# Attention in a two-layer network on one core: gate sums broadcast by DMA instead of spread by TensorE, and new sequences of work on every engine

## The chip, the cores and the metric

The kernel runs on one core of one Trainium2 chip. The metric is device time in microseconds (us), the median of several executions. The core's engines work side by side and wait for each other by semaphores: TensorE (PE in the profile; its weight loads are PEld), VectorE (DVE), ScalarE (ACT), GpSimd (POOL) and SyncE (SP), which here only issues DMAs.

## The reference

The network has two layers of experts and a mixer each, in the order experts, Mamba-like mixer, experts, experts, attention, experts. The change touches the attention alone (8 sequences of 512 tokens, 128 features, 8 groups of key and value, 2 query heads in each group):

```python
log_g = jax.nn.log_sigmoid(6.906768 + qkvg[..., QKV:])
q = _rope(q); k = _rope(k)
log_G = jnp.repeat(jnp.cumsum(log_g, axis=1), r, axis=2).transpose(0, 2, 1)
s = jnp.einsum('bthd,bshd->bhts', q, k) * scale
logits = DEG * jnp.log(jnp.abs(s) + 1e-30) + log_G[:, :, :, None] - log_G[:, :, None, :]
logits = jnp.where(mask, logits, -jnp.inf)          # mask: s <= t
a = jnp.exp(logits - max)                           # so a ~ s**2 * exp(G_t - G_s)
num = jnp.einsum('bhts,bshd->bthd', a, v); den = sum(a)
y = num / (den + 1e-06)                             # then a norm over d, and @ w_proj
```

Since `DEG` is 2, the kernel forms `(s * decay) ** 2` with `decay = exp((G_t - G_s) / 2)`, and needs one table `decay` of all later tokens t against earlier tokens s for each group of each sequence.

## The kernel before

`whole_net` runs the stages one after the other, each as blocks of five engine programs written out by hand. The attention is `power_attention`: first `gate_sums`, which adds up the log gates, then `attend`.

A "head" h in the code is one group of one sequence: 64 in all (8 sequences times 8 groups), each with its two query heads. A head's work is a chain over the engines:

- `project` (PE, L1650): q, k and v of 512 tokens into `p_ps`; `rope` and `add_qk` (DVE, L1459, L1460, L1466) turn q and k; `turn_qk` (PE, L1658, L1661) transposes them back into `p_ps`, and `keep_qk` (ACT, L1603, L1606) keeps them as `q_t` and `k_t`.
- `spread` (PE, L1669) brings the head's gate sums into all partitions of `g_ps`: a bf16 matmul of a selecting matrix with `gate_all`, in which each sum stands as three bf16 parts. `decay_off` (ACT, L1587, three Exp) forms the blocks off the diagonal, `mask` (PE, L1674) adds -1e30 above the diagonal of the diagonal blocks, and `decay_diagonal` (ACT, L1596, four Exp) forms these. There is one `decay` table.
- `score` (PE, L1692) in three parts x (512 columns of each query head), y (384 and 128) and z (256), where z goes to the banks of x; `weigh` (DVE, L1476) multiplies each part by `decay` into `a`; `square` (ACT, L1573) squares it in place.
- `largest` (DVE, L1486, L1489, L1491), `turn_top` (PE, L1719) and `read_top` (DVE, L1496) find the largest weight of each token; `value` (PE, L1707) multiplies by v; `keep_o` (ACT), `turn_o` (PE, L1725) and `divide` (DVE, L1503 to L1510) give y; `square_y` (ACT, L1617), `sum_squares` (DVE, L1516) and three POOL operations (L1552 adding epsilon, L1554 the power -0.5, L1559 the product) normalise it; `turn_y` (PE, L1733, into `g_ps` as well) and `keep_y` (ACT, L1622) turn it.
- every two heads `output_group` (PE, L1743) multiplies by `w_proj` into the bank that `value` uses, and `add_group` (DVE, L1523) adds the result to the stream.

All eight PSUM banks are taken. What stands in the loop of each engine's program is its order: an engine never takes a later instruction ahead of one that waits. Semaphores with counts (`Tally`) tie the engines together. PE's loop has one sequence for even heads and one for odd heads; DVE, ACT and POOL have one sequence for each head. SP has nothing to do in this block but to clear used semaphores.

Of the kernel before, what the change touches and what calls it, by code (L numbers as in the profile page):

```python
# [1224 lines left out]
def power_attention(net, held, xt_all, gate):  # L1225

    with ExitStack() as ctx:
        neg_gate_all = net.sbuf("pa_neg_gate_all", [P, NT, KV], F32, ctx)
        gate_all = net.sbuf("pa_gate_all", [GATE_ROWS, B * S], BF16, ctx)
        gate_sums(net, held, gate, neg_gate_all, gate_all)
        attend(net, held, xt_all, neg_gate_all, gate_all)


class AttentionWeights:


    def __init__(self, net, ctx):
# [9 lines left out]
        self.select = sb("select", [GATE_ROWS, KV, P])  # L1254
        self.select_b = net.sbuf("pa_select_b", [GATE_ROWS, KV, P], BF16, ctx)
        self.ident_b = net.sbuf("pa_ident_b", [P, P], BF16, ctx)
        self.mask_b = net.sbuf("pa_mask_b", [P, P], BF16, ctx)
# [6 lines left out]
                 (self.rope_c, "rope_c"), (self.rope_s, "rope_s"), (self.select, "select")]  # L1264
# [4 lines left out]
def gate_sums(net, held, gate, neg_gate_all, gate_all):  # L1269

    nc = net.nc
    with ExitStack() as ctx:
# [18 lines left out]
        tabled, w_scaled, rebased = (net.sem(f"pg_{n}", ctx) for n in ("tabled", "w_scaled", "rebased"))  # L1291
        w_g, w_proj, mask_b = held.w_g, held.w_proj, held.mask_b
        with nc.Block() as block:  # L1293
            @block.sync
            def _(sp):
                net.clear_retired(sp)

            @block.gpsimd
            def _(pool):
# [5 lines left out]
                link(pool.memset(parts[:, :, :], 0.0))  # L1305
                for u in range(2):
# [3 lines left out]
                pool.memset(mask_b[:, :], 0.0).then_inc(tabled, 1)  # L1310
                pool.wait_ge(tabled, 1)

                pool.affine_select(out=mask_b[:, :], in_=mask_b[:, :], compare_op=ALU.is_ge, fill=MASKED,
                                   base=0, pattern=[[1, P]], channel_multiplier=-1).then_inc(tabled, 1)

            @block.scalar
            def _(act):
# [4 lines left out]
                for b in range(B):  # L1322
                    act.wait_ge(row_turned, b + 1)
                    act.activation(gate_all[:, b * S:(b + 1) * S], row_ps[b % 2][:, :], ACT.Copy).then_inc(row_kept, 1)

            @block.vector
            def _(dve):
                link = Chain(dve, step)
                dve.wait_ge(made, 4)
# [7 lines left out]
                dve.tensor_copy(held.select_b[:, :, :], held.select[:, :, :])  # L1337
                dve.tensor_copy(held.ident_b[:, :], net.ident[:, :])
# [25 lines left out]
            def _(pe):  # L1364
# [10 lines left out]
                pe.wait_ge(made, 4)  # L1375
# [6 lines left out]
                for b in range(B):  # L1382
                    if b >= 2:
                        pe.wait_ge(row_kept, b - 1)
                    for t in range(TB):
                        last = pe.transpose(row_ps[b % 2][:, t * P:(t + 1) * P], parts[:, b * TB + t, :], net.ident[:, :])
# [3 lines left out]
def attend(net, held, xt_all, neg_gate_all, gate_all):  # L1390
# [16 lines left out]
    def group(h):  # L1407

        return there(h) and h % OUT_GROUP == 0

    with ExitStack() as ctx:
# [7 lines left out]
        decay = sb("decay", [P, SCORE_W])  # L1419
# [19 lines left out]
        select_b, ident_b, mask_b, v = held.select_b, held.ident_b, held.mask_b, held.v  # L1439
        minus_half, head_eps = held.minus_half, held.head_eps  # L1440

        names = ("projected rope_ab qk_added v_ready q_turned k_turned q_ready k_ready spread decay_off masked decay_ready "
# [3 lines left out]
        c = {n: Tally(net.sem(f"pa_{n}", ctx)) for n in names.split()}  # L1446

        with nc.Block() as block:
            @block.sync
            def _(sp):  # L1450
                net.clear_retired(sp)

            @block.vector
            def _(dve):
                def rope(h):

                    c["projected"].wait(dve, h + 1)
                    pairs = lambda ap: ap.rearrange("p t (h two) -> p t h two", two=2)
                    dve.tensor_tensor(rope_a[:, :, :], p_ps[:, :, 0:ROPE_W], rope_c[:, :, :], ALU.mult)  # L1459
# [3 lines left out]
                def add_qk(h):  # L1463
                    c["rope_ab"].wait(dve, h + 1)
                    c["k_turned"].wait(dve, h)
                    c["qk_added"].by(dve.tensor_tensor(qk[:, :, :], rope_a[:, :, :], rope_b[:, :, :], ALU.add))  # L1466

                def weigh(h, part):
# [3 lines left out]
                    if part == "x":  # L1472
# [5 lines left out]
                        in1=decay[:, at:at + width].unsqueeze(1).broadcast_to([P, RATIO, width]),  # L1478
                        op0=ALU.add, op1=ALU.mult))

                def largest(h):

                    block_row = lambda i: a[:, :, block_at(i, i):block_at(i, i) + (TB - i) * P]
                    c["top_turned"].wait(dve, h)
                    c["squared_y"].wait(dve, h + 1)
# [39 lines left out]
                for h in range(-1, heads + 2):  # L1525
                    if there(h + 1):
                        rope(h + 1)
# [420 lines left out]
```

## Time and profile before

| what | value |
|---|---|
| median of 3 runs (lowest, highest) | 1860.29 us (1856.07, 1860.47) |
| the profiled execution: its own time, its span | 1856.25 us, 1854.4 us |
| busy over the span: PE, DVE, ACT, POOL | 79%, 68%, 58%, 35% |
| `gate_sums`, from its first instruction | about 841.2 to 864.7 us of the span |
| `attend`, to the end of its last addition | 864.9 to 1675.8 us |

The attention is 45% of the span. The span is the time from the first to the last instruction; the run's own time is 1.9 us longer. An engine's busy time counts overlapping instructions once, so that the sum of durations in a group can be larger than the time the engine gives to it; a start-to-start distance in the timeline tells what a piece costs its engine.

### The profile page before, as it was taken

What the parts mean: (1) busy time and instruction counts of PE and PEld (TensorE: products, weight loads), DVE (VectorE), ACT (ScalarE), POOL (GpSimd) and SP (SyncE); (2) the same over time, 40 slices, a digit from 0 to 9 for tenths busy, and PEclk for the clock granted to TensorE, in tenths of its full rate; (3) what the DMA queues carried; (4) which work ended last, traced back from release to release, by engine and by line L of the source; (5) the groups of instructions that cost most, each with busy time, mean ns of one, the idle gap of its engine ahead of it and who ended that gap; (6) DMA issues with size and microseconds to landing.
All of it is one profiled execution on the core that took longest, in us unless ns stands there. A gap on an engine that the chain in (4) does not pass through costs nothing. (4 is left out here: it accounts for less than half of the span.)

```text
span 1854.4 us, 29762 instructions
## 1 busy us (share of the span) xinstructions
PE 1470.8 (79%) x9556; PEld 1070.6 (58%) x9556; DVE 1260.0 (68%) x2690; ACT 1073.6 (58%) x2666; POOL 651.0 (35%) x650
## 2 busy tenths in 40 slices
PE   3699648946994237946999999999999999985790
PEld 3599613446994227934556555555555555555790
DVE  5665368566553765553888888888888888875541
ACT  5366456563663334633676667667776667654460
POOL 0387374004863725260112222222212222220526
PEclk8699869976997557956999999999999999995895
DMA  6122421011221232210000000000000000001223
GB/s 207 36 69 75 149 53 26 1 52 35 72 74 47 74 99 59 57 47 1 1 1 1 1 1 1 1 1 1 1 1 1 1 1 1 1 1 46 57 57 91
DMA packets 74792, 69.48 MB, mean 37 GB/s; under 512 B 12192, under 2 KB 66992, under 8 KB 74384
## 3 DMA queue, kind: packets, MB, share of 16 engines
q1 hardware_dynamic: 61456, 40.55, 7.1%
q0 software_dynamic: 13184, 27.03, 6.0%
q8 instruction: 80, 1.31, 0.3%
q14 instruction: 72, 0.59, 0.1%
HBM read 42.63 MB, written 24.90 MB: 36 GB/s over the span
## 5 line engine op out<-in xcount | busy, mean ns | idle before, releaser
L622 POOL DMA_INDIRECT m_xg<-xn_rows,m_row_of x220 | 246.3, 1119 | 399.2 <-POOLq L457 299.4
L666 ACT ACTIVATE m_hid<-m_h_ps,m_wb 128x128 f32<-128x128 f32 x880 | 251.8, 369 | 127.7 <-PE m_h_ps L692 127.1
L640 DVE COPY m_wb<-l_experts 128x1156 f32 x220 | 178.9, 815 | 163.8 <-DVE m_ys L652 150.1
L692 PE MATMUL m_h_ps<-m_xg_t,m_wb 128*128 128x128 f32 x1760 | 239.2, 280 | 0.3
L1573 ACT ACTIVATE pa_a<-pa_a 128x1024 f32<-128x1024 f32 (+1 forms) x192 | 175.6, 915 | 102.5 <-DVE pa_a L1476 100.2
L700 PE MATMUL m_y_ps<-m_wb,m_hid 128*128 128x128 f32 x1760 | 233.7, 276 | 1.4 <-ACT m_hid L666 1.4
L1552 POOL TENSOR_TENSOR pa_y_rstd<-pa_sq_sum,pa_head_eps 128x8 f32<-128x8 f32 x64 | 12.9, 201 | 629.8 <-DVE pa_sq_sum L1516 629.8
L1476 DVE SCALAR_TENSOR_TENSOR pa_a<-pa_s_ps,pa_decay 128x1024 f32<-128x1024 f32 (+1 forms) x192 | 196.9, 1039 | 43.9 <-PE pa_o_ps L1707 25.2
L692 PEld LDWEIGHTS m_h_ps<-m_xg_t,m_wb 128*128 128x128 f32 x1760 | 220.7, 197 | 0.9 <-issue 0.9
L700 PEld LDWEIGHTS m_y_ps<-m_wb,m_hid 128*128 128x128 f32 x1760 | 215.1, 193 | 2.1 <-ACT m_hid L666 2.1
L1692 PE MATMUL pa_s_ps<-pa_q_t,pa_k_t 64*128 64x512 f32 (+3 forms) x1024 | 191.5, 472 | 0.9 <-ACT pa_k_t L1606 0.9
L1707 PE MATMUL pa_o_ps<-pa_a,pa_v 128*64 128x512 f32 (+3 forms) x1024 | 181.3, 454 | 1.0 <-DVE stream L1523 1.0
L1650 PE MATMUL pa_p_ps<-pa_w_group,pa_xt_all 128*128 128x256 f32 x512 | 125.6, 389 | 0.9 <-PEq L1293 0.9
L1692 PEld LDWEIGHTS pa_s_ps<-pa_q_t,pa_k_t 64*128 64x128 f32 x1024 | 83.5, 187 | 63.2 <-issue 45.6
L1094 POOL DMA_INDIRECT m_yl<-y_slots,m_slot_of x96 | 93.4, 973 | 72.9 <-issue 28.6
L660 ACT ACTIVATE m_xg_t<-m_gt_ps 128x128 f32<-128x128 f32 x220 | 64.6, 294 | 91.6 <-PE m_gt_ps L685 91.6
L1496 DVE TENSOR_REDUCE pa_top_row<-pa_s_ps 128x8 f32<-128x1024 f32 x64 | 78.4, 1225 | 56.2 <-PE pa_s_ps L1719 56.2
L1554 POOL TENSOR_TENSOR pa_y_rstd<-pa_y_rstd,pa_minus_half 128x8 f32<-128x8 f32 x64 | 104.8, 1637 | 5.0
L1650 PEld LDWEIGHTS pa_p_ps<-pa_w_group,pa_xt_all 128*128 128x128 f32 x512 | 93.0, 192 | 15.4 <-issue 1.4
L1707 PEld LDWEIGHTS pa_o_ps<-pa_a,pa_v 128*64 128x64 f32 x1024 | 54.5, 135 | 76.1 <-issue 76.1
L652 DVE TENSOR_TENSOR m_ys<-m_y_ps,m_wb 128x128 f32<-128x128 f32 x220 | 63.6, 289 | 50.7 <-PE m_y_ps L700 41.6
L1194 PE MATMUL m_cm_t_ps<-ident,m_cm_xn 128*128 128x128 f32 x64 | 17.8, 433 | 100.0 <-ACT m_cm_xn L236 100.0
(272 smaller groups left out, 2819.4 us busy)
## 6 DMA issues: line engine op xcount, KB each, us to landing
y_slots<-m_ys SPq DMA_DIRECT2D x220, 64.0 KB, 1.5
l_experts<-in_l_experts_dram SPq DMA_DIRECT2D x2, 4624.0 KB, 15.4
xn_rows<-m_nm_xn SPq DMA_DIRECT2D x24, 256.0 KB, 2.3
m_xg<-xn_rows,m_row_of POOLq DMA_INDIRECT x220
stream<-in_x_dram SPq DMA_DIRECT2D x8, 256.0 KB, 4.5
m_yl<-y_slots,m_slot_of POOLq DMA_INDIRECT x128, 2.5
xn_rows<-m_cm_xn SPq DMA_DIRECT2D x8, 256.0 KB, 2.2
out_dram<-stream SPq DMA_DIRECT2D x8, 256.0 KB, 2.4
```

What stands on the lines that cost most here:

```text
L622: pool.indirect_dma_start(xg[j % R][:, :], None, net.xn_rows, bass.IndirectOffsetOnAxis(ap=row_of[:, j:j + 1], axis=0)).then_inc(gathered[ ...
L640: c["w_ready"].by(dve.tensor_copy(wb[j % W_RING][:, :], flat(experts.weights[:, bass.ds(e, 1), :])))
L666: last = act.activation(hid[j % 2][:, k, :], h_ps[j % 2][:, k, :], ACT.Gelu, bias=wb[j % W_RING][:, B1_AT + k:B1_AT + k + 1])
L692: last = pe.matmul(h_ps[j % 2][:, k, :], wb[j % W_RING][:, k * P:(k + 1) * P], xg_t[j % 2][:, :], start=True, stop=True, skip_group_check= ...
L700: last = pe.matmul(y_ps[j % 2][:, 0:D], hid[j % 2][:, k, :], wb[j % W_RING][:, W2_AT + k * D:W2_AT + (k + 1) * D], start=k == 0, stop=k == ...
L1094: pool.indirect_dma_start(yl[u][:, k * TB + t, :], None, net.y_slots, bass.IndirectOffsetOnAxis(ap=slot_of[:, k, b * TB + t:b * TB + t + 1 ...
L1476: c[f"weighed_{part}"].by(dve.scalar_tensor_tensor(out=a[:, :, at:at + width], in0=pair_of[part][:, :, 0:width], scalar=SCORE_SCALE * SCOR ...
L1554: c["rstd_ready"].by(pool.tensor_tensor(y_rstd[:, :], y_rstd[:, :], minus_half[:, :], ALU.pow))
L1573: c[f"squared_{part}"].by(act.activation(cols, cols, ACT.Square))
L1650: last = pe.matmul(p_ps[:, t, :], xt_all[:, at:at + P], w_g[:, g, :], start=True, stop=True, skip_group_check=True)
L1692: last = pe.matmul(pair_of[part][:, u, to:to + (TB - i) * P], k_t[half, i * P:(i + 1) * P], q_t[half, i * P:], start=True, stop=True, skip ...
L1707: last = pe.matmul(o_ps[u * HD:(u + 1) * HD, i * P:], v[h % 2][:, i, :], a[:, u, at:at + (TB - i) * P], start=i == 0, stop=i == 2, skip_gr ...
```

## The change

`gate_sums` no longer splits the sums into three bf16 parts (ten DVE instructions and a memset of `parts` on POOL are gone). PE transposes the f32 sums themselves, ACT copies them to `gate_t`, and SP stores each sequence's eight rows in DRAM (`gate_rows`). In `attend`, SP loads for each head one row of 512 sums into all 128 partitions (`gate_row`, a ring of four, 256 KB each). ACT forms the whole decay table from there with four Exp (512, 384, 256 and 128 columns), into one of two `decay` tables; POOL then sets what lies above the diagonal to zero with two `affine_select`. `spread` and `mask` leave PE, and with them the wait of `turn_y` on the decay (both used `g_ps`).

All four engine programs are written as one loop over pairs of heads, in another order. PE scores a part earlier and `turn_q` and `turn_k` are separate; on DVE `rope` stands ahead of `read_top` and `weigh` z of the odd head behind its y; on ACT `make_decay` runs for a head later.

```diff
 def gate_sums(...)
+                for b in range(B):                                             # SP
+                    sp.wait_ge(row_kept, b + 1)
+                    sp.dma_start(gate_rows[:, b * S:(b + 1) * S], gate_t[:, b * S:(b + 1) * S]).then_inc(gate_stored, 16)
...
-                link(pool.memset(parts[:, :, :], 0.0))
...
-                link(dve.tensor_copy(rest[:, :, :], sums[:, :, :]))
-                for z in range(GATE_PARTS):
-                    part = parts[:, :, z * GATE_PART:z * GATE_PART + KV]
-                    link(dve.tensor_copy(part_b[:, :, :], rest[:, :, :]))
-                    link(dve.tensor_copy(part, part_b[:, :, :]))
-                    link(dve.tensor_tensor(rest[:, :, :], rest[:, :, :], part, ALU.subtract))
...
 def attend(...)
-        decay = sb("decay", [P, SCORE_W])
+        gate_row = [sb(f"gate_row{u}", [P, S]) for u in range(GATE_RING)]
+        decay = [sb(f"decay{u}", [P, SCORE_W]) for u in range(2)]
...
+                sp.wait_ge(gate_stored, 16 * B)
+                for h in range(heads):
+                    b, g = divmod(h, KV)
+                    c["decay_made"].wait(sp, h + 1 - GATE_RING)
+                    sp.dma_start(gate_row[h % GATE_RING][:, :], gate_rows[g:g + 1, b * S:(b + 1) * S].broadcast_to([P, S])
+                                 ).then_inc(gate_loaded[h % GATE_RING], 16)
...
+                def mask_diagonal(h):
+                    c["decay_made"].wait(pool, h + 1)
+                    rows = decay[h % 2]
+                    for both in (rows[:, 0:2 * S].rearrange("p (z w) -> p z w", z=2)[:, :, 0:P],
+                                 rows[:, SCORE_AT[3]:SCORE_AT[3] + 2 * P].rearrange("p (z w) -> p z w", z=2)):
+                        last = pool.affine_select(out=both, in_=both, compare_op=ALU.is_ge, fill=0.0, base=0,
+                                                  pattern=[[0, 2], [1, P]], channel_multiplier=-1)
+                    c["decay_ready"].by(last)
...
-                for h in range(heads):
-                    norm_factor(h)
-                    normalise(h)
+                for h in range(-4, heads + 1, 2):
+                    if there(h - 1):
+                        power(h - 1)
+                        normalise(h - 1)
+                    if there(h):
+                        add_eps(h)
+                    if there(h + 2):
+                        mask_diagonal(h + 2)
+                    if there(h):
+                        power(h)
+                    if there(h + 3):
+                        mask_diagonal(h + 3)
+                    if there(h):
+                        normalise(h)
+                    if there(h + 1):
+                        add_eps(h + 1)
...
+                def make_decay(h):
+                    b, g = divmod(h, KV)
+                    act.wait_ge(gate_loaded[h % GATE_RING], 16 * (h // GATE_RING + 1))
+                    c["weighed_z"].wait(act, h - 1)
+                    for i in range(TB):
+                        at = block_at(i, i)
+                        last = act.activation(decay[h % 2][:, at:at + (TB - i) * P], gate_row[h % GATE_RING][:, i * P:],
+                                              ACT.Exp, bias=neg_gate_all[:, b * TB + i, g:g + 1], scale=0.5)
+                    c["decay_made"].by(last)
```

On PE, in the middle of the attention before, an even head ran so, from its values of blocks 0 and 1 (`pa_o_ps<-pa_a,pa_v`) to the transposes of the largest weights (`pa_s_ps<-ident,pa_a`); `pa_g_ps` rows are `spread` and `mask`, `pa_p_ps<-ident,pa_qk` rows transpose the next head's q and k:

```order
L1707 MATMUL pa_o_ps<-pa_a,pa_v 64x512 x2
L1707 MATMUL pa_o_ps<-pa_a,pa_v 64x384 x2
L1669 MATMUL pa_g_ps<-pa_gate_all,pa_select_b 128x512
L1707 MATMUL pa_o_ps<-pa_a,pa_v 64x128 x2
L1658 MATMUL pa_p_ps<-ident,pa_qk 128x128 x4
L1661 MATMUL pa_p_ps<-ident,pa_qk 64x128 x4
L1707 MATMUL pa_o_ps<-pa_a,pa_v 64x256 x2
L1674 MATMUL pa_g_ps<-pa_mask_b,pa_ident_b 128x512
L1719 MATMUL pa_s_ps<-ident,pa_a 128x128
```

The same stretch of PE's program now, from the score z of an even head (`pa_s_ps<-pa_q_t,pa_k_t`) over the transposes of the next head's q and k, `turn_y` (`pa_g_ps<-ident,pa_y`), the values and the projection of the head after next to the transposes of the largest weights:

```order
L1737 MATMUL pa_s_ps<-pa_q_t,pa_k_t 128x256 x2
L1711 MATMUL pa_p_ps<-ident,pa_qk 128x128 x4
L1718 MATMUL pa_p_ps<-ident,pa_qk 64x128 x4
L1777 MATMUL pa_g_ps<-ident,pa_y 128x128 x4
L1752 MATMUL pa_o_ps<-pa_a,pa_v 64x512 x2
L1752 MATMUL pa_o_ps<-pa_a,pa_v 64x128 x2
L1752 MATMUL pa_o_ps<-pa_a,pa_v 64x384 x2
L1703 MATMUL pa_p_ps<-pa_w_group,pa_xt_all 128x256 x4
L1764 MATMUL pa_s_ps<-ident,pa_a 128x128
```

The transposes of the next head's q and k have moved ahead of the values, `project` between the values and the largest weights, and the two rows of `spread` and `mask` are gone.

On ACT, one head before, from the first Exp of its decay to the copy of the next head's v; the rows `pa_a<-pa_a` are `square` of x and y:

```order
L1587 ACTIVATE pa_decay<-pa_g_ps,pa_neg_gate_all 128x384
L1587 ACTIVATE pa_decay<-pa_g_ps,pa_neg_gate_all 128x256
L1587 ACTIVATE pa_decay<-pa_g_ps,pa_neg_gate_all 128x128
L1603 ACTIVATE pa_q_t<-pa_p_ps 128x512
L1606 ACTIVATE pa_k_t<-pa_p_ps 64x512 x2
L1596 ACTIVATE pa_decay<-pa_g_ps,pa_neg_gate_all 128x128 x4
L1612 ACTIVATE pa_o_t<-pa_o_ps 128x512
L1573 ACTIVATE pa_a<-pa_a 128x2x512 x2
L1622 ACTIVATE pa_y_t<-pa_g_ps 128x512
L1617 ACTIVATE pa_y_sq<-pa_y 128x512
L1578 ACTIVATE pa_v<-pa_p_ps 128x4x63
```

ACT's program now, from the squares of y and z of an odd head to its decay work for a later odd head and the squares of x and y of the next even head:

```order
L1613 ACTIVATE pa_a<-pa_a 128x2x256
L1651 ACTIVATE pa_y_sq<-pa_y 128x512
L1618 ACTIVATE pa_v<-pa_p_ps 128x4x63
L1646 ACTIVATE pa_o_t<-pa_o_ps 128x512
L1627 ACTIVATE pa_decay<-pa_gate_row,pa_neg_gate_all 128x512
L1627 ACTIVATE pa_decay<-pa_gate_row,pa_neg_gate_all 128x384
L1627 ACTIVATE pa_decay<-pa_gate_row,pa_neg_gate_all 128x256
L1627 ACTIVATE pa_decay<-pa_gate_row,pa_neg_gate_all 128x128
L1613 ACTIVATE pa_a<-pa_a 128x2x512 x2
L1640 ACTIVATE pa_k_t<-pa_p_ps 64x512 x2
L1634 ACTIVATE pa_q_t<-pa_p_ps 128x512
L1613 ACTIVATE pa_a<-pa_a 128x2x256
```

The decay of the odd head now comes behind `keep_o` of the head two before it, it is one run of four Exp instead of two runs of seven, and k and q are kept only after the squares of x and y.

## Rows read from the trace of the kernel before

**Rows 1.** 63 heads: window, its length; busy PE, PEld, DVE, ACT, POOL; PE's clock.

```profile
875.46:1649.47 774.01, 757.40 (x4627) 451.15 (x4626) 665.77 (x908) 538.98 (x1068) 177.33 (x185) 1.00 0.00 1
```

**Rows 2.** Timeline of PE over one pair of heads: start, length (us), work.

```profile
1249.29 0.70 PE L1692 MATMUL pa_s_ps<-pa_q_t,pa_k_t 64*128 64x256 f32 x4
...
1250.51 1.73 PE L1707 MATMUL pa_o_ps<-pa_a,pa_v 128*64 128x512 f32 x8
1252.17 0.39 PE L1669 MATMUL pa_g_ps<-pa_gate_all,pa_select_b 96*128 96x512 bf16 x1
1252.48 0.44 PE L1707 MATMUL pa_o_ps<-pa_a,pa_v 128*64 128x128 f32 x4
...
1253.91 0.65 PE L1707 MATMUL pa_o_ps<-pa_a,pa_v 128*64 128x256 f32 x4
1254.50 0.39 PE L1674 MATMUL pa_g_ps<-pa_mask_b,pa_ident_b 128*128 128x512 bf16 x1
1254.95 0.33 PE L1719 MATMUL pa_s_ps<-ident,pa_a 128*128 128x128 f32 x1
...
1257.64 1.14 PE L1692 MATMUL pa_s_ps<-pa_q_t,pa_k_t 64*128 64x384 f32 x8
1258.71 1.99 PE L1650 MATMUL pa_p_ps<-pa_w_group,pa_xt_all 128*128 128x256 f32 x8
1260.54 0.60 PE L1733 MATMUL pa_g_ps<-ident,pa_y 128*128 128x128 f32 x4
...
1263.71 0.38 PE L1669 MATMUL pa_g_ps<-pa_gate_all,pa_select_b 96*128 96x512 bf16 x1
1264.42 0.63 PE L1658 MATMUL pa_p_ps<-ident,pa_qk 128*128 128x128 f32 x4 [0.33 <-DVE pa_qk L1466]
...
1273.81 0.49 PE L1692 MATMUL pa_s_ps<-pa_q_t,pa_k_t 64*128 64x256 f32 x2
```

**Rows 3.** Timeline of DVE in the same pair.

```profile
1261.00 0.95 DVE L1459 TENSOR_TENSOR pa_rope_a<-pa_p_ps,pa_rope_c 128x768 f32<-128x768 f32 x1
1261.87 0.95 DVE L1460 TENSOR_TENSOR pa_rope_b<-pa_p_ps,pa_rope_s 128x768 f32<-128x768 f32 x1
...
1264.19 0.68 DVE L1523 TENSOR_TENSOR stream<-stream,pa_o_ps 128x512 f32<-128x512 f32 x1
...
1266.92 0.67 DVE L1516 TENSOR_REDUCE pa_sq_sum<-pa_y_sq 128x8 f32<-128x504 f32 x1
1268.67 1.22 DVE L1496 TENSOR_REDUCE pa_top_row<-pa_s_ps 128x8 f32<-128x1024 f32 x1 [1.09 <-PE pa_s_ps L1719]
1270.71 2.35 DVE L1476 SCALAR_TENSOR_TENSOR pa_a<-pa_s_ps,pa_decay 128x1024 f32<-128x1024 f32 x2 [0.81 <-PE pa_o_ps L1707]
```

**Rows 4.** Timeline of ACT in the same pair.

```profile
1264.13 1.20 ACT L1587 ACTIVATE pa_decay<-pa_g_ps,pa_neg_gate_all 128x384 f32<-128x384 f32 x3
...
1265.70 1.19 ACT L1606 ACTIVATE pa_k_t<-pa_p_ps 64x512 f32<-64x512 f32 x2
```

**Rows 5.** Timeline of POOL in the same pair.

```profile
1255.56 0.20 POOL L1552 TENSOR_TENSOR pa_y_rstd<-pa_sq_sum,pa_head_eps 128x8 f32<-128x8 f32 x1 [9.38 <-DVE pa_sq_sum L1516]
1255.84 1.64 POOL L1554 TENSOR_TENSOR pa_y_rstd<-pa_y_rstd,pa_minus_half 128x8 f32<-128x8 f32 x1
1257.55 1.04 POOL L1559 TENSOR_TENSOR pa_y<-pa_y,pa_y_rstd 128x512 f32<-128x512 f32 x1
```

**Rows 6.** POOL's groups by cost: busy us, mean ns of one.

```profile
L613 POOL TENSOR_SCALAR m_norm_w<-m_norm_w 128x256 f32<-128x256 f32 x2 | 2.6, 1286 | 0.1
L1302 POOL TENSOR_SCALAR_AFFINE_SELECT pg_up_to<-pg_ones 128x128 f32<-128x128 f32 x1 | 0.3, 292 | 0.1
```

**Rows 7.** The line of `add_qk`: lengths in ns, least, median, most.

```profile
L1466 DVE TENSOR_TENSOR pa_qk<-pa_rope_a,pa_rope_b x64: 944/946/958, 868.8 to 1644.1; 128x768 f32<-128x768 f32 x64
```

**Rows 8.** PE turns the gate sums (timeline); a 256 KB load (DMA issues).

```profile
857.45 6.59 PE L1386 MATMUL pg_row_ps<-ident,pg_parts 128*96 128x128 f32 x32 [5.48 <-DVEq L1358]
stream<-in_x_dram SPq DMA_DIRECT2D x8, 256.0 KB, 4.5
```

More of the change, by code:

```diff
@@ L1534, in _ @@
                     if there(h):
[L1535 removed]
+                        add_qk(h)
                     if there(h - 1):
[L1537 to L1544 removed]
+                        weigh(h - 1, "x")
+                    if there(h - 2):
+                        divide(h - 2)
@@ L1622, in keep_y @@
                     c["y_copied"].by(act.activation(y_t[h % 4][:, :], g_ps[:, :], ACT.Copy))
-                for h in range(-1, heads + 2):
+                for h in range(-4, heads + 2, 2):
                     if there(h):
-                        square(h, "x")
-                        square(h, "y")
+                        square(h, "z")
                     if there(h - 2):
@@ L1735, in turn_y, with output_group @@
                     c["y_turned"].by(last)
-                def output_group(first, h):
+                def output_group(first):
                     c["y_copied"].wait(pe, first + OUT_GROUP)
-                    c["y_raw"].wait(pe, min(h, heads))
+                    c["y_raw"].wait(pe, min(first + OUT_GROUP + 1, heads))
                     for k in range(OUT_GROUP):
@@ L1746, in output_group @@
                     c["group_ready"].by(last)
-                for h in range(-1, heads + 2):
+                for h in range(-2, heads + 4, 2):
+                    if there(h - 1):
+                        score(h - 1, "y")
+                    if there(h):
+                        turn_q(h)
+                    if there(h - 1):
+                        score(h - 1, "z")
+                    if there(h):
+                        turn_k(h)
+                    if there(h - 4):
+                        output_group(h - 4)
+                    if there(h + 1):
+                        project(h + 1)
+                    if there(h - 1):
+                        value(h - 1, (0, 1, 3))
+                        turn_top(h - 1)
+                        value(h - 1, (2,))
+                    if there(h):
+                        score(h, "x")
+                    if there(h - 1):
+                        turn_o(h - 1)
@@ new lines, in _ @@
+                        score(h, "z")
+                    if there(h + 1):
+                        turn_q(h + 1)
+                        turn_k(h + 1)
+                    if there(h - 2):
+                        turn_y(h - 2)
+                    if there(h):
+                        value(h, (0, 3, 1))
+                    if there(h + 2):
+                        project(h + 2)
+                    if there(h):
+                        turn_top(h)
+                        value(h, (2,))
@@ L1803, in program @@
+                    if there(h + 1):
+                        score(h + 1, "x")
+                    if there(h):
+                        turn_o(h)
+                    if there(h - 1):
+                        turn_y(h - 1)
 def program(nc, dram, out, stages):
```

269 lines of the change are left out of this document (115 added, 154 removed).

## The prediction

> **What bounds the kernel now.** I read the windows by stage first. From the first weighing of scores to that of the last head, 63 heads take 774.01 us, PE is busy for 757.40 of them at its full clock (1.00, the 2.4 GHz level) and DVE for 665.77 [rows 1]. So PE is the engine to look at, and DVE stands 14% below the window. A busy PE isn't yet a full one, though, since the ends of matmuls are modelled. So I went on to the timeline of one pair of heads and took distances from start to start. From the score z of one even head to that of the next even head, 1249.29 to 1273.81, a pair takes 24.52 us [rows 2]. Nearly every piece of PE in it starts a steady distance after the one ahead; the places where PE stands are those around `spread` and `mask`: the first `spread` takes 0.31 us (1252.17 to 1252.48), the second 0.71 (1263.71 to 1264.42), with a wait for `add_qk` in it, and `mask` 0.45 (1254.50 to 1254.95), with the wait for the largest weights behind it [rows 2]. PE's queue sets the pace, and an instruction that leaves it gives its time back, if nothing else is late in its place.
>
> **What the change takes from PE.** Two spreads and two masks in a pair: 0.31 + 0.71 + 0.45 by the rows, and the second mask, which stands between values with no wait, at the bare 0.31 of a bf16 matmul of the same 512 columns. That is 1.78 us. What is left of PE's pair, 24.52 - 1.78 = 22.74 us, is work that the change only reorders. The transposes, scores, values and projections are the same in number and shape.
>
> **What it puts elsewhere.** Let E be an even head, O the odd head after it, O' the odd head before it.
>
> ACT makes four Exp for seven. Three took 1.20 us and a pass of 512 columns 0.6 (two copies of k took 1.19) [rows 4], so a decay table costs 1.8 us. ACT had slack (538.98 of 774.01 busy [rows 1]) and gains some.
>
> POOL gets two `affine_select` of 256 columns for each head. Before shows none of this size. One of 128 columns took 0.29 [rows 6]; so 0.29 to 0.58 for one. I take 0.45, as part of the 0.29 doesn't grow with the columns. An unlike operation of 256 columns took 1.29 [rows 6]; I keep that as the far bound.
>
> DMA: one load of 256 KB for each head. A load of this size took 4.5 us [rows 8], and the ring lets it start as soon as the decay of four heads earlier is made, three heads (over 30 us) ahead of its use. SP has nothing else in its queue but clearing semaphores, which nobody in this block waits for. I cost the loads at nothing; without the ring it would be up to 4.5 us a head.
>
> **New waits, in PE's order.** I walked one pair, E and O', through the new sequences with the distances of the rows.
>
> First, score z of E waits for the weighing of x of E. Both follow from the end of `output_group`. On PE stand `project` 1.83, values 1.66 + 0.44 + 0.59, the block from the transposes of the largest weights to `turn_o` 2.69 (1254.95 to 1257.64) and score y 1.07: 8.28 us [rows 2]. On DVE, which can't add the group to the stream before PE has made it, stand `add_group` to the third `largest` 3.3 to 3.4 (1264.19 to 1267.59, five instructions), two halves of `rope` and `add_qk` at 0.87 each, `read_top` 1.14 and the weighing 1.2 [rows 3]: 8.3 us, and some 0.15 for two releases. So PE waits about 0.2 us.
>
> Second, `turn_y` of O' waits for POOL. From score z of E, PE needs 1.22 (score z and `turn_y`, to 1250.51), 0.99 (q and k of O: 1252.48 to 1253.91, less 0.44 for the value ahead), 2.10, 1.83, 2.69 and 0.59, together 9.42 us, to come there [rows 2]. The other way round: weighing y until 1.1, on ACT the square of y 1.1, k and q 1.8, square z 0.6, `keep_y` 0.6 and `square_y` 0.6 [rows 4], `sum_squares` 0.67 on DVE [rows 3], and on POOL 3.03 (1255.56 to 1258.59) [rows 5]: 9.5 to 9.6. PE waits 0 to 0.2 us; I take 0.1.
>
> Third, `turn_y` of E waits for `normalise` of E, and in POOL's queue the mask of the head after next stands ahead of that. Its decay is made only behind `keep_o` of O. From the last value of O on, ACT needs 0.6 + 1.8, POOL twice the select's price x and 1.04 [rows 4, 5], with releases 3.6 + 2x; PE meanwhile has 1.7 (the block of 2.69 less eight transposes, about 1.0), 1.07, the 0.2 of the first wait, 0.6 and 0.99, or 4.6 us of its own [rows 2]. The wait is 2x - 1.0: nothing for x = 0.45, 0.16 at 0.58. I take 0.05.
>
> The pair then takes 22.74 + 0.2 + 0.1 + 0.05 = 23.1 us, 1.42 less than before. Over 63 heads, 31.5 pairs, this is 44.7 us.
>
> **The two ends.** Before, PE stood 5.48 us until DVE had split the sums into three parts [rows 8]; most of this wait goes. Against it, the sums now make a way through DRAM: a store and a load in a row, up to twice 4.5 us, of which the first head's projection and turning hide a part (875.46 - 864.98 = 10.5 us pass before the first weighing). ACT makes the first decay ahead of the copy of v, so that what comes late there is late for all. Between -5.5 and +3.5 us; I take -1.
>
> **Sum.** 44.7 + 1 = 45.7 us off. The profiled execution took 1856.25 us (span 1854.4); that gives 1810.5. The median of the runs shown, 1860.29, lies 4.0 higher. I forecast **1812 us**, between 1810.5 and 1814.5.
>
> **Rivals.**
>
> *PE alone decides.* The three waits don't appear, ACT and DVE being ahead by overlap (neighbours on DVE overlap by 0.08: 0.95 long, 0.87 apart [rows 3]), and the start gains its full 5 us. Then a pair takes 22.74, 56 us less, and the time is about 1795. For it: each wait is small against what the rows can tell. Against it: three engines must keep up at 97% of PE's pace.
>
> *The selects are dear, and it ends slower.* All in one place: two masks ahead of `normalise` in POOL's queue, and behind it `turn_y` of E, which holds up PE's values. The wait is 2x - 1.0. At the 1.29 us of the far bound it is 1.6, the pair takes 24.6 to 24.7, and the time is about 1860, as before. At the price of POOL's power, 1.64 [rows 5], it is 2.3, the pair 25.3, and the time about 1880. It decides from x = 1.2 on. Against it: the 0.29 for 128 columns. For it: nothing of this size and stride has run.
>
> *POOL and DVE get in each other's way.* POOL works in the pair for twice 2.9 us and four selects, some 7.6 us, and DVE's `add_qk` and `largest`, which read two tiles of SBUF, for about 6 of 23. In my walk the power of E ends 0.4 us before `add_qk` on the chain to the weighing of x. If one held the other up there, with half of 1.64 us on average, a pair would take 23.9 and the time would be about 1836; the whole 1.64 in each pair gives 24.7, as before. `add_qk` never took more than 0.958 us, median 0.946 [rows 7], but before POOL worked beside `read_top` and the weighing alone, 1255.56 to 1258.59 [rows 5], so that this row doesn't test it. The Trainium skill (SBUF — State Buffer, section "Who interferes with whom") speaks for this rival: a DVE instruction with two SBUF inputs and a GpSimd instruction that reads SBUF exclude each other, and the later one waits for the whole of the earlier. By that rule the collisions that my walk nearly has become certain as soon as POOL runs half a microsecond later; by the row alone they cost nothing.
>
> *Waits that the walk doesn't see*, from orders that fit only on average: up to 24.2 a pair, 1846.
>
> That the removed matmuls were hidden anyway I rule out: with DVE idle for 108 of 774 us and ACT for 235 [rows 1], nothing else could have set the pace.
>
> **Chances.** Forecast, 1797 to 1826: 0.55. PE alone: 0.11. Collisions or unseen waits, 1826 to 1850: 0.17. As before, by dear selects or whole collisions: 0.06. Slower by either: 0.11. The range that leaves out about 2 in 10 is 1795 to 1846; the forecast's own is 1800 to 1824. A measurement of this kernel can tell about 0.3%, 5.6 us. Faster by more: 0.82; within: 0.07; slower: 0.11.
>
> **What would show it.** In the steady part, a pair of 23.1 us from score z to score z of even heads, no PE row on `pa_g_ps` but `turn_y`, PE waits of 0.1 to 0.3 us at score z and at `turn_y`. The selects near 0.45 us. `add_qk` still at 0.946. No wait of ACT for DMA but at the first heads, and the first weighing some 1 us earlier. It would be wrong if `turn_y` waited over 1 us for POOL, if `add_qk` or `largest` had grown, or if PE waited at `project` for q and k, which ACT now keeps behind two squares.

## The result and the profile after

The changed kernel takes 1801.84 us (1801.50 to 1802.09), before 1858.73 in the same comparison: a ratio of 0.969, with a 95% interval of 0.968 to 0.9705. It is faster, inside the range and 10 us below the forecast. The profiled execution took 1801.5 us, its span 1799.8.

The window from the first weighing to that of the last head, to be read beside [rows 1]: length; busy PE, PEld, DVE, ACT, POOL with their instructions; PE's clock, DMA share, GB/s.

```profile
877.18:1597.60 720.42, 701.31 (x4485) 442.60 (x4486) 659.62 (x906) 503.33 (x878) 226.33 (x312) 1.00 0.08 23
```

63 heads take 720.42 us for 774.01, so a pair takes 22.87 for 24.57, at the same full clock. This is 53.6 of the 54.6 us that the span lost. At the ends, the stretch from the first instruction on the gate sums to the first weighing grew by 0.54, the tail behind the last head shrank by 2.8, and the stages ahead took 1.2 us more.

PE over one pair, from score z to score z of even heads, to be read beside [rows 2]:

```profile
1199.86 0.70 PE L1737 MATMUL pa_s_ps<-pa_q_t,pa_k_t 64*128 64x256 f32 x4 [0.31 <-DVE pa_a L1466]
...
1200.99 0.60 PE L1718 MATMUL pa_p_ps<-ident,pa_qk 128*64 128x128 f32 x4
1201.48 0.66 PE L1777 MATMUL pa_g_ps<-ident,pa_y 128*128 128x128 f32 x4
1202.07 1.94 PE L1752 MATMUL pa_o_ps<-pa_a,pa_v 128*64 128x512 f32 x12
1203.94 1.99 PE L1703 MATMUL pa_p_ps<-pa_w_group,pa_xt_all 128*128 128x256 f32 x8
...
1208.38 0.66 PE L1770 MATMUL pa_o_ps<-ident,pa_o_t 128*128 128x128 f32 x4
1209.20 0.66 PE L1777 MATMUL pa_g_ps<-ident,pa_y 128*128 128x128 f32 x4 [0.16 <-POOL pa_y L1586]
1209.79 1.14 PE L1737 MATMUL pa_s_ps<-pa_q_t,pa_k_t 64*128 64x384 f32 x8
...
1222.77 0.70 PE L1737 MATMUL pa_s_ps<-pa_q_t,pa_k_t 64*128 64x256 f32 x4 [0.32 <-DVE pa_a L1466]
```

The `pa_g_ps` rows are `turn_y` alone. Two waits are left, at score z for DVE and at `turn_y` of the odd head for POOL. The rows mark 0.31 and 0.16. From start to start it is a little more: `turn_y` begins 0.82 after `turn_o`, and 0.49 where nothing is late (1200.99 to 1201.48), so 0.33. Score z begins 1.45 after score y, whose own step is 1.07 (1209.79 to 1210.86), so 0.38.

The lines of the new work, as the page and POOL's groups have them:

```profile
L1627 ACT ACTIVATE pa_decay<-pa_gate_row,pa_neg_gate_all 128x512 f32<-128x512 f32 (+3 forms) x256 | 122.2, 555 | 3.3 <-DMA pa_gate_row<-pa_gate_rows 3.3
pa_gate_row<-pa_gate_rows SPq DMA_DIRECT2D x64, 256.0 KB, 3.3
L1570 POOL TENSOR_SCALAR_AFFINE_SELECT pa_decay<-pa_decay 128x256 f32<-128x256 f32 x128 | 49.1, 407 | 107.5 <-ACT pa_decay L1627 107.5
```

ACT waits for a load once, 3.3 us at the first head. A select takes 0.407 us, a decay table of four Exp 1.91 (122.2 us over 64 heads).

### The profile page after: what moved, and what is told of

Read it like the earlier page. It is cut to its first block and busy times, and to the rows that moved or that the text cites. A ratio compares the mean times of both kernels' runs of the same rounds, so it can differ in the third digit from the quotient of the medians.

```text
span 1799.8 us, 29499 instructions
## 1 busy us (share of the span) xinstructions
PE 1417.0 (79%) x9428; PEld 1060.5 (59%) x9428; DVE 1253.9 (70%) x2678; ACT 1038.3 (58%) x2474; POOL 701.4 (39%) x775
## 5 line engine op out<-in xcount | busy, mean ns | idle before, releaser
L620 POOL DMA_INDIRECT m_xg<-xn_rows,m_row_of x220 | 250.3, 1138 | 396.3 <-POOLq L455 301.1
L1737 PE MATMUL pa_s_ps<-pa_q_t,pa_k_t 64*128 64x512 f32 (+3 forms) x1024 | 189.9, 469 | 11.2 <-DVE pa_a L1466 11.2
L1613 ACT ACTIVATE pa_a<-pa_a 128x1024 f32<-128x1024 f32 (+1 forms) x192 | 171.9, 911 | 28.9 <-DVE pa_a L1466 25.8
L1577 POOL TENSOR_TENSOR pa_y_rstd<-pa_sq_sum,pa_head_eps 128x8 f32<-128x8 f32 x64 | 16.5, 258 | 424.8 <-DVE pa_sq_sum L1509 424.8
L1752 PE MATMUL pa_o_ps<-pa_a,pa_v 128*64 128x512 f32 (+3 forms) x1024 | 166.2, 445 | 1.0 <-DVE stream L1516 1.0
L1627 ACT ACTIVATE pa_decay<-pa_gate_row,pa_neg_gate_all 128x512 f32<-128x512 f32 (+3 forms) x256 | 122.2, 555 | 3.3 <-DMA pa_gate_row<-pa_gate_rows 3.3
L1752 PEld LDWEIGHTS pa_o_ps<-pa_a,pa_v 128*64 128x64 f32 x1024 | 60.7, 136 | 75.3 <-issue 74.7
```

Of the source, the lines that this page charges most:

```text
L620: pool.indirect_dma_start(xg[j % R][:, :], None, net.xn_rows, bass.IndirectOffsetOnAxis(ap=row_of[:, j:j + 1], axis=0)).then_inc(gathered[ ...
L1613: c[f"squared_{part}"].by(act.activation(cols, cols, ACT.Square))
L1627: last = act.activation(decay[h % 2][:, at:at + (TB - i) * P], gate_row[h % GATE_RING][:, i * P:], ACT.Exp, bias=neg_gate_all[:, b * TB + ...
L1737: last = pe.matmul(pair_of[part][:, u, to:to + (TB - i) * P], k_t[half, i * P:(i + 1) * P], q_t[half, i * P:], start=True, stop=True, skip ...
L1752: last = pe.matmul(o_ps[u * HD:(u + 1) * HD, i * P:], v[h % 2][:, i, :], a[:, u, at:at + (TB - i) * P], start=i == 0, stop=i == 2, skip_gr ...
```

## The experiments

"Pair" is, in every row, the time from the first weighing to that of the last head, over 31.5. Ratios are to the kernel before.

| run | us | ratio (95%) | pair |
|---|---|---|---|
| before / after | 1858.73 / 1801.84 | 0.969 (0.968 to 0.9705) | 24.57 / 22.87 |
| e1 four matmuls back | 1811.88 | 0.9756 (0.9741 to 0.9771) | 23.21 |
| e9 eight | 1836.47 | 0.9886 (0.9869 to 0.9902) | 24.00 |
| e2 old sequences | 1847.18 | 0.9947 (0.993 to 0.9964) | 24.41 |
| e7 e2, third largest short | 1842.48 | 0.9912 (0.9896 to 0.9927) | 24.20 |
| e10 e2, add_qk first | 1890.97 | 1.0159 (1.0137 to 1.018) | 25.89 |
| e12 e2, Exp split | 1859.21 | 1.0001 (0.9989 to 1.0012) | 24.80 |
| e3 masks tripled | 1832.01 | 0.9864 (0.9849 to 0.9879) | 23.84 |
| e5 normalise first | 1819.57 | 0.9791 (0.9778 to 0.9805) | 23.42 |
| e8 third largest short | 1795.43 | 0.9664 (0.9646 to 0.9681) | 22.69 |
| e4 ring of one | 1800.87 | 0.9683 (0.9668 to 0.9698) | 22.83 |
| e6 v first | 1798.30 | 0.9684 (0.9667 to 0.97) | 22.82 |
| e11 e6, x first | 1805.16 | 0.9706 (0.969 to 0.9722) | 23.03 |

**e1: matmuls back, in the new sequences.**

```diff
 def turn_y(h):
+    c["y_copied"].wait(pe, h)
+    for _ in range(2):
+        pe.matmul(g_ps, fill_w, fill_x, ...)    # bf16, 512 columns
     c["y_ready"].wait(pe, h + 1)
-    c["y_copied"].wait(pe, h)
```

> The changed kernel with four bf16 matmuls of 512 columns put back into PE's queue in each pair of heads: two ahead of the wait of each turn_y, with constant operands and no semaphore, so that nothing but PE's time comes back (their product is overwritten). Theory (PE's queue sets the pace, and what left it is the gain): each takes the 0.22 to 0.31 us that the removed ones took apart from their waits, 0.9 to 1.24 in a pair; the wait of 0.16 at turn_y of the even head takes up part of it, so a pair goes from 22.9 to between 23.65 and 24.15, and the time to between 1825 and 1841 us. Rival (the new sequences gave the gain, by taking waits away, and the removed matmuls stood in idle time): the time stays at about 1802 us.

Neither the theory nor the rival: 0.34 us a pair more. PE at the two places (the fillers are on `pa_fill_x`):

```profile
1203.37 0.60 PE L1722 MATMUL pa_p_ps<-ident,pa_qk 128*64 128x128 f32 x4
1203.81 0.60 PE L1780 MATMUL pa_g_ps<-pa_fill_x,pa_fill_w 128*128 128x512 bf16 x2
...
1204.77 1.94 PE L1756 MATMUL pa_o_ps<-pa_a,pa_v 128*64 128x512 f32 x12
...
1211.08 0.66 PE L1774 MATMUL pa_o_ps<-ident,pa_o_t 128*128 128x128 f32 x4
...
1212.54 1.14 PE L1741 MATMUL pa_s_ps<-pa_q_t,pa_k_t 64*128 64x384 f32 x8
```

From `turn_k` to the values it is now 1.40 for 1.08, two fillers for 0.32. From `turn_o` to score y it is 1.46 for 1.41, of which 0.33 had been the wait: 0.38 for two. So four such matmuls cost PE about 0.70 in a pair, not 1.78, and half of that was covered by the wait that was there.

**e9: eight of them.** `range(4)` for `range(2)`.

> The changed kernel with eight of the bf16 matmuls in a pair for the four of the earlier run, four ahead of each turn_y. There four cost 0.3 us a pair, less than the 0.9 to 1.24 that were expected, with two of them taking 0.43 us on PE: a part went into the wait at turn_y, a part into the ends of their neighbours. Theory (in the new sequences PE is on the chain at both places, and this cover is used up): four more cost their whole 0.86 us a pair, 1836 to 1841 us. Rival (something other than PE sets the pace in the new sequences too): about 1820 us or less.

As the theory had it, 0.79 us a pair more than e1 for 0.86. Once that cover is used up, PE's time counts one for one in the new sequences.

**e2: old sequences, without the matmuls.** The four loops are those of before, less `spread` and `mask`.

```diff
 # ACT, behind square z
-decay_off(h + 1)
+make_decay(h + 1)
 keep_q(h + 1); keep_k(h + 1)
-decay_diagonal(h + 1)
 # POOL, ahead of the norm of h - 1
+mask_diagonal(h + 1)
```

> The decay as in the changed kernel (loads by DMA, Exp from SBUF, two tables, masks on POOL), but the four sequences of work as before the change, without spread and mask; make_decay stands where the first part of the decay stood, mask_diagonal of a head ahead of POOL's work for the head before. Theory (the gain is the matmuls that left PE; the sequences only keep waits small): most of the 1.4 to 1.8 us a pair stays, 22.7 to 23.5 us a pair and 1797 to 1822 us. Rival (the sequences carry the gain, since the old ones would make PE wait for DVE and POOL as soon as PE is quicker): 24 us a pair or more, 1838 us or more. In the profile the waits of PE at score and turn_y tell which.

The rival. With PE rid of all four, a pair gets 0.16 us shorter. One pair of PE, with its waits:

```profile
1242.67 1.94 PE L1705 MATMUL pa_o_ps<-pa_a,pa_v 128*64 128x512 f32 x12
1245.08 0.63 PE L1664 MATMUL pa_p_ps<-ident,pa_qk 128*128 128x128 f32 x4 [0.47 <-DVE pa_qk L1456]
...
1246.07 0.65 PE L1705 MATMUL pa_o_ps<-pa_a,pa_v 128*64 128x256 f32 x4
1247.35 0.33 PE L1717 MATMUL pa_s_ps<-ident,pa_a 128*128 128x128 f32 x1 [0.63 <-DVE pa_top L1484]
...
1254.20 2.05 PE L1740 MATMUL pa_o_ps<-pa_w_proj,pa_y_t 128*128 128x128 f32 x16
1256.80 0.63 PE L1664 MATMUL pa_p_ps<-ident,pa_qk 128*128 128x128 f32 x4 [0.54 <-DVE pa_qk L1456]
...
1257.79 1.73 PE L1705 MATMUL pa_o_ps<-pa_a,pa_v 128*64 128x512 f32 x8
1259.51 0.33 PE L1717 MATMUL pa_s_ps<-ident,pa_a 128*128 128x128 f32 x1
```

Where three of the four matmuls stood, PE now stands: 1.64 us marked. The same places in the kernel before, besides those of [rows 2], and DVE's rows that end just ahead of them:

```profile
1252.92 0.63 PE L1658 MATMUL pa_p_ps<-ident,pa_qk 128*128 128x128 f32 x4
...
1261.83 2.05 PE L1743 MATMUL pa_o_ps<-pa_w_proj,pa_y_t 128*128 128x128 f32 x16
...
1265.42 1.08 PE L1707 MATMUL pa_o_ps<-pa_a,pa_v 128*64 128x512 f32 x4
...
1267.54 0.33 PE L1719 MATMUL pa_s_ps<-ident,pa_a 128*128 128x128 f32 x1
```

```profile
1251.83 0.94 DVE L1466 TENSOR_TENSOR pa_qk<-pa_rope_a,pa_rope_b 128x768 f32<-128x768 f32 x1
...
1254.47 0.43 DVE L1491 TENSOR_TENSOR pa_top<-pa_top,pa_a 128x256 f32<-128x256 f32 x1
...
1263.33 0.95 DVE L1466 TENSOR_TENSOR pa_qk<-pa_rope_a,pa_rope_b 128x768 f32<-128x768 f32 x1
```

`turn_q` starts 0.15 us behind the end of `add_qk` in both kernels, in all 64 heads. So it waited for DVE before the change too, and `spread` stood in that wait: from the values to `turn_q` PE needs 2.41 us with it and without it (1250.51 to 1252.92, 1242.67 to 1245.08), and from `output_group` to `turn_q` 2.59 and 2.60. The mask of the even head stood there too, since `turn_top` starts 0.05 behind the end of the third `largest`. Only the mask of the odd head was on PE's path: from the values to `turn_top` 2.12 us with it and 1.72 without.

Of these 0.40 us e2 loses 0.24 again in the even head, where the stretch from the last value to `turn_top` grew from 1.04 to 1.28. That is the price of the new masks, which POOL makes beside the third `largest`. It took 0.42 to 0.43 us in before; in this pair it takes 0.67 and 0.51:

```profile
1246.63 0.67 DVE L1484 TENSOR_TENSOR pa_top<-pa_top,pa_a 128x256 f32<-128x256 f32 x1
...
1258.95 0.51 DVE L1484 TENSOR_TENSOR pa_top<-pa_top,pa_a 128x256 f32<-128x256 f32 x1
```

The walk back through this pair goes, in one half, `add_qk` and `largest` (DVE), `turn_top` (PE), `read_top`, weighing, `divide` and `rope` (DVE); in the other `add_qk` (DVE), `turn_q` to the values behind score x (PE), weighing, `divide` and `rope` (DVE): a chain on which each engine is idle in turn.

**e7: less work on that chain.**

```diff
-dve.tensor_tensor(top[:, :, 3 * P:], top[:, :, 3 * P:], block_row, ALU.max)
+dve.tensor_tensor(top[:, :, 3*P:3*P+8], top[:, :, 3*P:3*P+8], block_row[:, :, 0:8], ALU.max)
```

> The run with the sequences of before and the decay made off PE, 1847 us, again, with DVE's third largest on 8 columns in place of 256 (the weights of the last block are then not in the maximum). That takes about 0.3 to 0.4 us of DVE from each head and nothing from PE. Theory, new after the run of the old sequences: there the pace is set by a chain that goes back and forth between DVE and PE (largest on DVE, the transposes of the largest on PE, read_top and weighing on DVE), with each of the two idle in turn, and not by PE's queue: 0.6 to 0.8 us a pair less, 1822 to 1828 us. Rival (PE's queue sets the pace there too): 1847 us.

About a third of the least that was expected, 0.21 us a pair. The instruction gave 0.25 for a head (0.67 to 0.42, 0.51 to 0.26). The chain passes through the third `largest` in one half of the pair; in the other the cut gives 0.06 at most (values to `turn_top` 1.72 to 1.66). That DVE's work counts there holds; my size was wrong. In the half that counts the instruction is now as long as in the kernel before, so this run also shows what the missing matmuls are worth in the old sequences without the price of the masks: 24.57 - 24.20, some 0.4 us a pair.

**e8: the same cut in the new sequences.**

> The changed kernel with the same cut, the third largest on 8 columns. In the new sequences one of a pair's two lies on DVE between add_group and the weighing of x, behind which PE waits 0.31 at score z, and the other ahead of sum_squares, behind which PE waits 0.16 at turn_y. Theory (these two waits are DVE's and POOL's chains and shrink one for one, the rest is PE's): 0.2 to 0.3 us a pair less, 1792 to 1796 us, far less than the same cut gives in the old sequences. Rival (the old chain still sets the pace): 0.6 us or more a pair, 1783 us or less; second rival (PE's own time is the whole of it): 1802 us.

0.18 us a pair less: no wait is marked in the pair I read, and PE's wait at its scores over the whole kernel falls from 11.2 us, all for DVE, to 3.6, of which 1.7 for DVE. This was close to the theory and shows the wait at score z to be DVE's chain.

**e10: add_qk ahead of the weighing of z, in the old sequences.**

```diff
-weigh(h, "z")
 add_qk(h + 1)
+weigh(h, "z")
```

> The run with the sequences of before and the decay off PE again (1847 us, 24.4 us a pair), with one exchange on DVE: add_qk of the next head ahead of the weighing of z. Neither engine has less to do. Theory (the pace there is a chain to and fro between DVE and PE; in one half of the pair it goes from DVE's add_qk to PE's turn_q, which waits 0.54 us there): the 0.6 us of the weighing leaves the chain in that half, 0.4 to 0.6 us a pair, 1828 to 1834 us; in the other half the chain goes on through largest on DVE, and nothing is won. Rival (PE's queue, or DVE's busy time, sets the pace): 1847 us.

Refuted, and the other way: 1.48 us a pair more than e2. `turn_q` hardly waits any more (9.7 us in all for 39.1), but ACT does. Its rows, and then PE's row of score x:

```profile
1247.59 0.63 ACT L1586 ACTIVATE pa_a<-pa_a 128x512 f32<-128x512 f32 x1 [0.94 <-DVE pa_a L1466]
1248.13 1.90 ACT L1600 ACTIVATE pa_decay<-pa_gate_row,pa_neg_gate_all 128x512 f32<-128x512 f32 x4
...
1250.42 1.18 ACT L1613 ACTIVATE pa_k_t<-pa_p_ps 64x512 f32<-64x512 f32 x2
```

```profile
1251.69 1.13 PE L1692 MATMUL pa_s_ps<-pa_q_t,pa_k_t 64*128 64x512 f32 x4 [0.87 <-issue]
```

The square of z comes later, with it the four Exp and the copies of q and k, and score x starts just behind the end of the copy of k (1251.60). A second chain, DVE to ACT to PE, was nearly as long as the first: in the pair of e2 the copy of k ended 0.27 us ahead of score x (1248.10 and 1248.37).

**e12: is e2 slow only because of where I put the Exp?**

```diff
+make_decay(h + 1, (0, 1))   # behind square y, ahead of keep_y
 ...
-make_decay(h + 1)
 keep_q(h + 1); keep_k(h + 1)
+make_decay(h + 1, (2, 3))
```

> The run with the sequences of before and the decay off PE again (1847 us, 24.4 us a pair), with the best place in ACT's old sequence that its trace shows: two of the four Exp ahead of keep_y, where ACT stands 0.98 us, the other two behind keep_k. So nothing of the decay is ahead of the copies of q and k, and the masks come later on POOL, beside read_top instead of the third largest, which they stretched from 0.42 to 0.67 and 0.51 us. It asks whether the old sequences were slow only because the four Exp stood in a bad place. Theory (the chain to and fro between add_qk and largest on DVE and turn_q and turn_top on PE sets the pace there, and only what the masks stretched in it comes back): 0.25 to 0.35 us a pair, 1835 to 1841 us. Rival (the place of the Exp was the whole of it, and the removed matmuls give their time back in the old sequences as well): 1815 us or less.

Missed by a wait of my own making:

```profile
1252.46 0.63 PE L1666 MATMUL pa_p_ps<-ident,pa_qk 128*128 128x128 f32 x4 [0.46 <-DVE pa_qk L1456]
1254.49 0.33 PE L1719 MATMUL pa_s_ps<-ident,pa_a 128*128 128x128 f32 x1 [0.39 <-DVE pa_top L1484]
1262.31 2.05 PE L1742 MATMUL pa_o_ps<-pa_w_proj,pa_y_t 128*128 128x128 f32 x16 [1.02 <-ACT pa_y_t L1627]
```

`output_group` waits 1.02 us for `keep_y`, which now stands behind two Exp. The waits at `turn_q` and `turn_top` of the even half are still there, the second shorter by 0.24 since no mask runs beside the third `largest` (0.42 again), though nothing of the decay is ahead of q and k. So the place of the Exp does not make those; whether an order of ACT exists that makes the old sequences fast stays open.

**e3: masks tripled.** Four more selects a head, of the decay into a tile that nobody reads.

> The changed kernel with four further affine_select of 256 columns on POOL for each head, from the decay into a tile that nobody reads, so that the mask of a head costs POOL six selects of 0.407 us for two. Theory (the wait of the prediction, two masks' price less 1.0 us at turn_y of the even head): 6 x 0.407 - 1.0 = 1.44 us of wait in a pair for 0.16 now, so the pair takes 24.2 us and the time is about 1842 us (1830 to 1850). Rival (POOL has room there and the wait of 0.16 comes from elsewhere): 1802 us. If add_qk and largest, which read two tiles, are held up whole by POOL's instructions, their mean grows from 1.0 us by more than 0.2.

`turn_y` of the even head (the last row; the first is score z) waits 1.34 us by the mark and 1.45 by distance (1212.14 to 1214.08, less the 0.49 of `turn_k`), where the prediction's formula gives 1.44:

```profile
1211.02 0.70 PE L1744 MATMUL pa_s_ps<-pa_q_t,pa_k_t 64*128 64x256 f32 x4 [0.30 <-DVE pa_a L1467]
...
1212.14 0.60 PE L1725 MATMUL pa_p_ps<-ident,pa_qk 128*64 128x128 f32 x4
1214.08 0.66 PE L1784 MATMUL pa_g_ps<-ident,pa_y 128*128 128x128 f32 x4 [1.34 <-POOL pa_y L1593]
```

The pair grew by 0.97, not 1.4, mostly since the 0.33 at the other `turn_y` went away. The mechanism was right, with room for 1.0 us of selects. `add_qk` did not grow here (mean 0.948 us).

**e5: normalise ahead of the second mask.**

```diff
 power(h)
+normalise(h)
 mask_diagonal(h + 3)
-normalise(h)
```

> The changed kernel with POOL's normalise of the even head ahead of the mask of the head after next. Its turn_y waits for nothing as it is, so nothing is won there: normalise comes some 3 us earlier, and then runs beside add_qk of the odd head, which is followed by the weighing that score z waits for. Theory (a POOL instruction on two tiles stretches add_qk by 0.16 us, as it does beside the other normalise): 0.1 to 0.16 us more a pair, 1805 to 1807 us. Rival (no such stretch, or none that matters): 1802 us. Second rival (they exclude each other for a whole instruction): up to 1 us a pair, 1830 us.

Between the theory and the second rival: 0.55 us a pair, since `add_qk` of the odd head grew by 0.60, and score z waits 0.91. First `add_qk` of the odd head and the `normalise` beside it in this run, then `add_qk` of the even head and the other `normalise` in the changed kernel:

```profile
1206.39 1.54 DVE L1456 TENSOR_TENSOR pa_qk<-pa_rope_a,pa_rope_b 128x768 f32<-128x768 f32 x1
1206.08 1.04 POOL L1586 TENSOR_TENSOR pa_y<-pa_y,pa_y_rstd 128x512 f32<-128x512 f32 x1
```

```profile
1208.85 1.11 DVE L1456 TENSOR_TENSOR pa_qk<-pa_rope_a,pa_rope_b 128x768 f32<-128x768 f32 x1
1208.10 1.04 POOL L1586 TENSOR_TENSOR pa_y<-pa_y,pa_y_rstd 128x512 f32<-128x512 f32 x1
```

`add_qk` ends 0.81 us after the end of `normalise` in the one (1207.93 and 1207.12) and 0.82 in the other (1209.96 and 1209.14), whatever their overlap.

**e4: ring of one.** `GATE_RING = 1`.

> The changed kernel with one buffer for the loaded gate sums in place of four, so that a load may only start when the decay of the head before has been made. Theory (a decay is made about every 11.4 us, a load lands 3.3 us after its issue): hidden all the same, 1802 us, at most 3.5 us more for the second head at the start. Rival (the statement of the prediction that without the ring up to 4.5 us a head would show): 1802 + 200 us or more.

Hidden: 1800.87 us. ACT waits for a load 2.6 us in all.

**e6: v first.** On ACT `keep_v(0)`, `keep_q(0)`, `keep_k(0)` ahead of `make_decay(0)`.

> The changed kernel with one move at the start of attention: on ACT the copies of v, q and k of the first head stand ahead of its first decay, which waits 3.3 us for its load. Theory (at the start the gain of the shorter split was given back because v, and with it PE's turn_q, stood behind the decay): the first weighing comes 1.5 to 3 us earlier and the time falls to 1799 to 1800 us. Rival (the path to the first weighing runs through the decay itself, which the weighing needs as well, and then this loses what it wins): within 0.5 us of 1802.

The median is 3.5 us lower, though the intervals of the two ratios overlap. In the traces, from the first `project` of attention to the first weighing it is 13.98 us for 16.65: 2.67 less, as expected. PE's `turn_q` of the first head, after and in this run:

```profile
867.31 1.12 PE L1711 MATMUL pa_p_ps<-ident,pa_qk 128*128 128x128 f32 x4 [4.81 <-ACT pa_v L1618]
```

```profile
864.08 0.63 PE L1716 MATMUL pa_p_ps<-ident,pa_qk 128*128 128x128 f32 x4 [3.00 <-DVE pa_qk L1456]
```

Of the complete kernels, this one has the lowest median; e4's, 1.0 us below the changed kernel, is not clear of it.

**e11: e6 with the weighing of x ahead of add_qk.**

```diff
+weigh(h - 2, "x")
 add_qk(h - 1)
-weigh(h - 2, "x")
 weigh(h - 2, "y")
```

> The run with the copy of v first (1798 us), with one exchange on DVE: the weighing of x of the even head ahead of add_qk of the odd head, so that x is weighed 0.75 to 0.87 us earlier and score z no longer waits 0.31. Theory (a second chain is as long: from the weighing of y, which stays where it was, through ACT, POOL's power and normalise, turn_y and output_group to add_group, 22.97 us by the distances in the trace of the changed kernel against 22.87 a pair): the wait moves from score z to turn_y, and the time stays within 4 us of 1798. Rival (the wait at score z is the only one that counts): 0.3 us a pair less, 1788 us.

The wait at score z is gone, and nothing is won: 6.9 us more than e6 by the medians, where the theory allowed 4 (the intervals of the ratios overlap). The waits went to `turn_q` (0.16) and to `turn_y` of the even head (0.48), not to that of the odd head as I had it.

## Why the prediction was right, and where not

**PE's queue sets the pace of before.** This step failed: "an instruction that leaves it gives its time back, if nothing else is late in its place". DVE was as late in three of the four places, and the rows of before show it (e2): `turn_q` starts 0.15 us behind `add_qk` in every head. The 0.33 marked at the second `spread` was this wait; the prediction counted it as time that comes back. With the matmuls gone and the sequences kept, 0.16 us a pair comes back (e2), or some 0.4 without the price of the masks (e7). With the sequences new and PE's load put back (e1), 1.36 of the 1.70 us are there all the same; with both, the last 0.34. So in either order about 80% of the gain goes with the new sequences, and some 0.4 us of it at most with the matmuls. (e1 puts back PE's time alone, without the waits on DVE and ACT that `spread` and `mask` had; e2 has one place of the Exp, of which e12 tried another.) What the sequences take away is DVE's standing: over the whole kernel DVE waited 56.2 us ahead of `read_top` and 43.9 ahead of the weighings in before, 40.7 and 45.2 in e2, and 2.9 and 1.0 in the changed kernel as in e1. Which of the four reordered sequences does it, no run separates. My ground for ruling out hidden matmuls, DVE and ACT idle for 108 and 235 us, says nothing against a chain that goes to and fro between engines.

**The 1.78 us.** It was read as PE's work. e1 puts the work at 0.70; the other 1.1 was standing at the same places, mostly without a mark in the rows. The sum came out near because this standing was taken off with the matmuls and the waits were then counted anew, in the new order. That is the part that carried the forecast, not the reading of before. There was luck in it too: PE's own work was put 0.58 us too high and the waits 0.36 too low (0.35 for 0.71 by distance), and these two misses partly cancel.

**The new waits.** Score z 0.2: marked 0.31, by distance 0.38. `turn_y` of the odd head 0.1: 0.16, by distance 0.33. `turn_y` of the even head 0.05: none, and its formula held in e3.

**What is left of PE's pair.** Forecast 22.74, measured 22.87 - 0.38 - 0.33 = 22.16. Some 0.4 of the difference is in the values: blocks 0, 1 and 3 take 1.87 us in one piece (1202.07 to 1203.94), with block 2's 0.58 2.45, where the cut-up values of before took 2.69 in the even head [rows 2] and, by the same trace, 2.60 in the odd one. So the pair came to 22.87 for 23.1, and the 63 heads lost 53.6 us for the 44.7 forecast: 8.9 more, nearly the whole distance from 1810.5 to the 1801.5 of the profiled execution.

**ACT, POOL, DMA.** A decay table 1.91 us (1.8 forecast), a select 0.407 (0.45), the loads hidden; but not thanks to the ring, as e4 shows. "Up to 4.5 us a head without it" was wrong, since decays are 11.4 us apart.

**The ends.** Forecast -1, measured +0.54 and -2.8. At the start PE no longer stands 5.48 us [rows 8], but ACT's first decay waits 3.30 us for its load with the copy of v behind it (e6).

**Rivals.** PE alone: it did not come, since the waits appeared and the start gained nothing; e9 shows PE's time to count one for one only once the 0.33 of cover at `turn_y` is used up. Dear selects: refuted. Unseen waits: PE's rows of the pair mark none. Collisions of POOL and DVE: they happen, but on DVE the changed kernel meets them only at `add_qk` of the even head, 0.16 us that PE does not wait for; the mean of `add_qk` rose to 1.022 us, where I said that it would stay at 0.946 [rows 7]. With `normalise` some 3 us earlier (e5) they cost 17.7 us.

## What to carry to other kernels

A queue that is busy 98% of a window can still be one link of a chain that goes to and fro between engines. Before pricing an instruction by the distance to the next one, ask whether that distance is work; putting bare work of the same size back, or taking it alone away, tells it. So does a look at the end of what the next instruction needs: where it starts the same short time behind another engine's end in every round, as `turn_q` did, the piece ahead of it stands in a wait, marked or not. When an order is changed, count each engine's own work and walk the waits anew, as was done here, and look for the second chain behind the first: four of these edits only moved a wait or made a new one (e5, e10, e11, e12).

## What the runs showed of the hardware

DVE's `add_qk`, which reads two tiles in SBUF, takes 0.945 us alone, and 1.11 and 1.54 beside a `normalise` of POOL that is already running, with the same 0.81 to 0.82 us from the end of one to the end of the other. So all but some 0.13 us of it comes behind the end of `normalise`. It holds the other way round too: in e7 the two selects of a mask took 1.21 us for 0.77, beside the second `largest`, and ended 0.63 behind its end (1258.80 and 1258.17):

```profile
1257.48 0.69 DVE L1481 TENSOR_TENSOR pa_top<-pa_top,pa_a 128x512 f32<-128x512 f32 x1
1257.59 1.21 POOL L1550 TENSOR_SCALAR_AFFINE_SELECT pa_decay<-pa_decay 128x256 f32<-128x256 f32 x2 [7.40 <-ACT pa_decay L1598]
```

The Trainium skill (SBUF — State Buffer, section "Who interferes with whom") says that the later of the two waits for the whole of the earlier. These rows agree, but for the first 0.13 us.

A short bf16 matmul of 512 columns cost 0.16 to 0.22 us of PE's queue among f32 work (e1; e9, where `range(4)` adds 0.43 at each place), where its place in before took 0.31 to 0.71 [rows 2].
